# Marks of edges from padded f16 rows, and 48 instead of 64 accumulator rows to a group, in a graph layer on one core

## Chip, cores and metric

The kernel runs on one core of one Trainium2 chip. The metric is the device time of one execution in microseconds; the time before is the median of three runs, 2741.47 us (2724.73 to 2747.71).

## What is computed

One layer of a graph network over 12,500 nodes with 16 features and 400,000 edges, whose targets `dst` come sorted. Every edge carries 64 numbers of its own (`edge_attr_64`) and a weight.

```python
def _ref(feat, review_feat, edge_w, src_idx, dst_idx, W_node, W_review):
    h = feat @ W_node.T                       # 12500 x 16
    rf = review_feat @ W_review.T             # 400000 x 64 -> x 16
    m = (h[src_idx] + rf) * edge_w
    return jax.ops.segment_sum(m, dst_idx, num_segments=12500)
...
h = jnp.maximum(_layernorm(x, axis=-1), 0.0)
x = x + _ref(h, edge_attr_64, edge_weight1, src, dst, W_node, W_review)
```

## The kernel before, in words

**Tiling.** The edges are cut into 3125 tiles of 128 (an edge to a partition), and five tiles (J = 5, 640 edges) make a group; there are 625 groups. Since `dst` is sorted, the targets of one group lie close together: they fall into a window of WINDOW = 64 consecutive nodes that begins at the group's smallest target (`base_row`). `rel_t[128, 3125]` holds each edge's target minus that base, in float32. W_node and W_review are applied only at the very end, to the sums, so that what is summed per node are the 64 edge numbers and the 16 of `h`.

**The work of one group.** DVE makes the marks (`find_hits`, L746): a 128 x (5 x 64) array that is 1 where the edge's relative target equals the window's row. ACT multiplies them with the edges' weights (`weigh`, L545: five activations of 128x64, one for each tile). PE sums (L1005, L1014): for each tile one matrix product, with the edges' values as the loaded operand (128 x 80 or 128 x 96) and the weighted marks as the moving one (128 x 64); in float32 the trace shows two instructions for each. DVE adds the result into `acc`, at the columns of the group's window (L767, L775). The windows of neighbouring groups overlap, so the additions are in a chain (`acc_step`).

**Two kinds of groups.** In 250 "p" groups the 16 values of `h` for each edge come by a gather from HBM: POOL issues five indirect transfers for a group (L487), with eight buffers (`vals_p`, RP = 8). In 375 "s" groups they come by PE: `look_up` (L979) multiplies a table of `h` (split in two f16 parts) with one-hot columns that DVE made (L702), DVE chooses among blocks by masks (`choose`, L737 and L742), PE turns the result around (L987), and `unsort` (L993) brings it into the edges' order with permutations that DVE made from f16 rows padded to six (`make_perm`, L757: `edge_no[128,128,6]` against `pos_t[...,6]`). ACT copies that beside the edge numbers (L558).

**Stages and order.** The program of each engine is written out by hand, and engines meet through counting semaphores. After a start of about 165 us (transposes of the index rows by PE, a sort by DVE, clearing of buffers by POOL) come 16 steps of phase 0 (look-ups and p sums), then a loop of 14 iterations with 16 steps each, and a last phase without look-ups. In a step of the loop, PE does `look_up`, then `unsort` for the groups of the step, `sum_p`, and one or two `sum_s`; DVE does `choose` of the step before, `make_hot`, the addition of the p group, permutations, the first s addition, marks of a p group, the second s addition, marks of s groups; ACT copies the unsorted rows, then weighs a p group and the s groups. POOL waits, ahead of the five gathers of a p group, for the p sum that frees their buffer (`summed_p`), and does nothing else in the loop. SP issues the loads of the edge numbers and of the index rows. In the last phase, besides, DVE works out whether another pass over all edges is needed, and shifts `rel_t` and `base_row` for it (L906, L910); with the data of this case there is one pass.

Of the kernel before, what the change touches and what calls it, by code (L numbers as in the profile page):

```python
# [5 lines left out]
ALU = mybir.AluOpType  # L6
# [7 lines left out]
P = 128  # L14
J = 5
GROUP = J * P
WINDOW = 64
# [68 lines left out]
def bass_gnn_preln(  # L86
# [47 lines left out]
    with ExitStack() as ctx:  # L134
# [5 lines left out]

        acc = sb("acc", [FS, N + WINDOW])
        rel_t = sb("rel_t", [P, TILES])
        wgt_t = sb("wgt_t", [P, TILES])
# [35 lines left out]
        mid = sb("mid", [P, RS * J * (FS + WINDOW + WINDOW // 2)])  # L179
        vals_s = mid[:, 0:RS * J * FS].rearrange("p (s j f) -> p s j f", s=RS, f=FS)  # L180
        sel_s = mid[:, RS * J * FS:RS * J * (FS + WINDOW)].rearrange("p (s j w) -> p s j w", s=RS, w=WINDOW)
        hit_s = mid[:, RS * J * (FS + WINDOW):].bitcast(F16).rearrange("p (s j w) -> p s j w", s=RS, w=WINDOW)
        x_sb = mid[0:C, 0:NP * H].rearrange("p (i f) -> p i f", f=H)
        xc = mid[0:C, NP * H:2 * NP * H].rearrange("p (i f) -> p i f", f=H)
        sq = mid[0:C, 2 * NP * H:3 * NP * H].rearrange("p (i f) -> p i f", f=H)
# [3 lines left out]
        hit_p = sb("hit_p", [P, RH, J, WINDOW], F16)  # L189
# [7 lines left out]
        iota_i = sel_p[:, 0, 0:2, :].rearrange("p j w -> p (j w)").bitcast(I32)  # L197
        back_row = sel_p[:, 0, 2:4, :].rearrange("p j w -> p (j w)")
        stat = sel_p[0:C, 1:3].rearrange("p s j w -> p (s j w)")[:, 0:4 * NP].rearrange("p (k i) -> p k i", k=4)
# [6 lines left out]
        start_row = sb("start_row", [P, P])  # L206
        top_row = sb("top_row", [P, P])
        limit = sb("limit", [P, P])
# [7 lines left out]
        base_row = sb("base_row", [1, NG], I32)  # L216
# [34 lines left out]
        rel_done = sem("rel_done")  # L251
        span_done = sem("span_done")
# [13 lines left out]
        NEXT = 20  # L266
# [185 lines left out]
        def _(pool):  # L452
# [18 lines left out]
            nc.gpsimd.memset(w_cols[:], 0.0)  # L471
            nc.gpsimd.memset(pos_t[:], 0.0).then_inc(made, 1)
            nc.gpsimd.memset(acc[:], 0.0).then_inc(acc_step, 1)
# [22 lines left out]
        def _(act):  # L496
# [102 lines left out]
        def _(dve):  # L599
# [60 lines left out]
            link(nc.vector.tensor_scalar(start_row[:], iota[:], 98.0 / 128.0, 49.0 / 128.0, ALU.mult, ALU.add))  # L660
            link(nc.vector.tensor_tensor(start_row[:], start_row[:], back_row, ALU.subtract))
            link(nc.vector.tensor_scalar(start_row[:], start_row[:], 0.0, 1.0 / 256.0 - 0.5, ALU.max, ALU.add))
            link(nc.vector.tensor_scalar(start_row[:], start_row[:], ROUNDER, None, ALU.add))
            link(nc.vector.tensor_scalar(start_row[:], start_row[:], ROUNDER, None, ALU.subtract))
            link(nc.vector.tensor_scalar(top_row[:], width_row[:], float(-NA), float(CHUNKS), ALU.mult, ALU.add))
            link(nc.vector.tensor_tensor(start_row[:], start_row[:], top_row[:], ALU.min))
            link(nc.vector.tensor_scalar(start_row[:], start_row[:], float(P), None, ALU.mult))

            dve.wait_ge(span_in, 16)
            nc.vector.tensor_copy(base_row[:], span_row[:, 0, :])  # L670
# [27 lines left out]
            nc.vector.tensor_scalar(limit[:], width_row[:], 2.0, None, ALU.subtract)  # L698
# [12 lines left out]
            with dve.Fori(0, end) as ps:  # L711
# [33 lines left out]
                def find_hits(hit, tile):  # L745
                    return nc.vector.tensor_tensor(hit, iota[:, 0:WINDOW].unsqueeze(1).to_broadcast([P, J, WINDOW]),  # L746
                                                   rel_t[:, bass.ds(tile, J)].unsqueeze(2).to_broadcast([P, J, WINDOW]), ALU.is_equal)


                def hits_p(q, x):  # L750
                    find_hits(hit_p[:, x % RH], q * J).then_inc(hit_p_in, 1)
# [347 lines left out]
```

## Time and profile before

| what | value |
|---|---|
| median of three runs | 2741.47 us |
| the profiled execution's own time | 2724.56 us |
| its span (first to last instruction) | 2722.7 us |
| mean granted clock of PE | 0.788 |
| PE busy (matmuls) | 1997.1 us, 73% |
| PEld busy (weight loads, beside PE) | 1865.2 us, 69% |
| DVE busy | 1601.5 us, 59% |
| POOL busy | 1378.0 us, 51% |
| ACT busy | 908.4 us, 33% |

The profiled execution is one run, 16.9 us shorter than the median of the three. Busy shares are means over stages with different limits; the engines overlap. A group (line, engine, operation, tiles, shape) shows how often it ran, its busy time, the mean of one instruction, and how long the engine stood idle just ahead of it, with what ended that wait. In timelines each row is a run of equal instructions: start, duration, engine, line, count and, in brackets, the idle time before it. "issue" stands for idle time that no wait in the profile explains. A clock of 1.00 is 2.4 GHz for PE, 0.50 is 1.2 GHz.

### The profile page before, as it was taken

The page shows a single profiled execution, that of the slowest core. Times are in us where ns is not written, and L with a number is a line of the kernel's source. Part 1 is how long each engine was busy: PE and PEld are TensorE (multiplying, and loading weights), DVE is VectorE, ACT ScalarE, POOL GpSimd, SP SyncE. Part 2 cuts the span into 40 slices and gives each one's busy share as a digit, 9 for nine tenths or more (in the row PEclk, how much of TensorE's full clock was granted, in tenths as well). Part 3 has the DMA queues.
Part 4 walks back from the last instruction along what each step waited for, and adds up shares of the span by engine and source line. Part 5 has one row for each costly group of instructions (what it writes and reads, how often), then busy time and mean ns, then how long its engine had stood idle before and what let it go on. Part 6 is the DMA issues. An engine that isn't in the chain of part 4 may idle for free.

```text
span 2722.7 us, 75085 instructions
## 1 busy us (share of the span) xinstructions
PE 1997.1 (73%) x23874; PEld 1865.2 (69%) x23874; DVE 1601.5 (59%) x3975; ACT 908.4 (33%) x3561; POOL 1378.0 (51%) x1301
## 2 busy tenths in 40 slices
PE   1056677777878777787787777777777787777866
PEld 1046677776777777777777777777777777777765
DVE  6945555656555555565665555555565555656554
ACT  2021332333333333333433324333343333334333
POOL 3535545555455555555555554454555555555440
PEclk9578787888778778787887877878788887888755
DMA  3322223333232333233233333233333332333342
GB/s 111 43 64 60 58 67 68 81 68 78 67 71 67 78 69 72 63 70 84 66 72 81 67 68 77 67 70 67 69 81 67 78 74 64 81 75 78 69 64 42
DMA packets 512172, 191.43 MB, mean 70 GB/s; under 512 B 472234, under 2 KB 495359, under 8 KB 511479
## 3 DMA queue, kind: packets, MB, share of 16 engines
q1 hardware_dynamic: 469361, 173.64, 26.6%
q0 software_dynamic: 40000, 10.32, 4.0%
q8 instruction: 223, 3.65, 0.5%
q10 hardware_dynamic: 2368, 2.02, 0.3%
q14 instruction: 220, 1.80, 0.2%
HBM read 182.96 MB, written 2.89 MB: 68 GB/s over the span
## 4 chain that ended last, share of the span: by engine, by line
PE 65%; issue 21%; DVE 7%; another core or an unknown queue 2%; DMA 2%; ACT 2%; DVEq 1%; ACTq 0%; SPq 0%
PE found L979 34%; PE seg L1014 16%; PE seg L1005 8%; PE edge_h L993 4%; PE found L987 1%; DMA big<-in_dst_dram 1%; ACT mid L545 1%; DVE big L742 1%; DVE big L702 1%; DVE by_rank L652 1%; DVE big L652 1%; DVE big L653 1%; DVE by_rank L653 1%; DVE perm L757 1%
## 5 line engine op out<-in xcount | busy, mean ns | idle before, releaser
L487 POOL DMA_INDIRECT vals_p<-h_ext,idx_t x1250 | 1363.0, 1090 | 1257.8 <-PE seg L1005 872.3
L979 PE MATMUL found<-table,big 128*128 128x128 f16 (+4 forms) x15360 | 1082.2, 234 | 427.5 <-issue 388.3
L979 PEld LDWEIGHTS found<-table,big 128*128 128x128 f16 x15360 | 972.6, 112 | 522.6 <-issue 517.2
L545 ACT ACTIVATE sel_p<-hit_p,wgt_t 128x64 f32<-128x64 f16 x1250 | 325.5, 336 | 1321.6 <-DVE hit_p L746 671.8
L742 DVE COPY_PREDICATED big<-mask,found 125x128 f32<-125x128 uint8 x1440 | 433.5, 301 | 217.7 <-DVE big L742 14.3
L1014 PE MATMUL seg<-mid 128*96 128x64 f32 x3750 | 516.9, 314 | 49.9 <-ACT mid L558 26.3
L1014 PEld LDWEIGHTS seg<-mid 128*96 128x96 f32 x3750 | 496.6, 228 | 53.6 <-issue 44.0
L545 ACT ACTIVATE mid<-mid,wgt_t 128x64 f32<-128x64 f16 x1875 | 468.1, 333 | 14.5 <-DVE mid L746 14.5
L737 DVE TENSOR_TENSOR big<-found,mask 125x128 f32<-125x128 f32 x240 | 69.8, 291 | 536.2 <-PE found L979 384.4
L702 DVE TENSOR_SCALAR big<-low_all,own 128x2004 f16<-128x2004 f16 x484 | 344.0, 753 | 11.7 <-DMA low_all<-low_dram 11.7
L1005 PE MATMUL seg<-sel_p,vals_p 128*80 128x64 f32 x2500 | 310.5, 283 | 46.4 <-issue 45.7
L1005 PEld LDWEIGHTS seg<-sel_p,vals_p 128*80 128x80 f32 x2500 | 275.4, 195 | 60.3 <-issue 59.1
L993 PE MATMUL edge_h<-by_rank,perm 128*128 128x32 f16 x1875 | 173.4, 240 | 59.4 <-issue 44.9
L757 DVE TENSOR_TENSOR perm<-edge_no,pos_t 128x768 f16<-128x768 f16 x375 | 193.0, 547 | 0.0
L993 PEld LDWEIGHTS edge_h<-by_rank,perm 128*128 128x128 f16 x1875 | 135.6, 130 | 70.5 <-issue 58.9
L775 DVE SCALAR_TENSOR_TENSOR acc<-seg,count_s,acc 96x64 f32 x375 | 104.9, 280 | 111.0 <-issue 82.2
L746 DVE TENSOR_TENSOR mid<-iota,rel_t 128x320 f16<-128x320 f32 x375 | 168.5, 481 | 0.0
L767 DVE SCALAR_TENSOR_TENSOR acc<-seg,count_p,acc 80x64 f32 x250 | 68.9, 275 | 151.9 <-issue 150.1
L558 ACT COPY mid<-edge_h 128x160 f32<-128x160 f32 x375 | 91.9, 286 | 193.7 <-PE edge_h L993 156.4
L746 DVE TENSOR_TENSOR hit_p<-iota,rel_t 128x320 f16<-128x320 f32 x250 | 119.7, 479 | 3.3 <-issue 3.3
L564 ACT CAST by_rank<-found 128x1000 f16<-128x1000 f32 x30 | 29.8, 992 | 126.2 <-PE found L987 57.5
L940 PE MATMUL found<-ident,big 125*128 125x125 f32 x75 | 14.5, 359 | 58.2 <-ACT big L498 28.7
(128 smaller groups left out, 364.2 us busy)
## 6 DMA issues: line engine op xcount, KB each, us to landing
low_all<-low_dram SPq DMA_DIRECT2D x120, 501.0 KB
mid<-in_edge_attr_dram SPq DMA_DIRECT2D x375, 160.0 KB
vals_p<-in_edge_attr_dram SPq DMA_DIRECT2D x250, 160.0 KB
vals_p<-h_ext,idx_t POOLq DMA_INDIRECT x1250
big<-in_src_dram SPq DMA_DIRECT2D x1, 1562.5 KB
big<-in_dst_dram SPq DMA_DIRECT2D x1, 1562.5 KB
big<-in_edge_weight_dram SPq DMA_DIRECT2D x1, 1562.5 KB
h_ext<-mid SPq DMA_DIRECT2D x2, 781.2 KB
```

What stands on the lines that cost most here:

```text
L487: pool.indirect_dma_start(vals_p[:, q % RP, j, R:F], None, h_ext, bass.IndirectOffsetOnAxis(ap=idx_t[:, q * J + j:q * J + j + 1], axis=0), ...
L545: last = nc.scalar.activation(sel[:, j, :], hit[:, j, :], ACT.Copy, scale=wgt_t[:, bass.ds(tile + j, 1)])
L558: nc.scalar.copy(vals_s[:, g % RS, :, R:FS], edge_of(g).rearrange("p (q f) -> p q f", f=2 * H)).then_inc(h_placed, 1)
L702: return nc.vector.tensor_scalar(hot[:, k, a, :], low_all[:, k, :], own[:, a:a + 1], None, ALU.is_equal)
L742: nc.vector.copy_predicated(found_h[:, ranks, :], mask[:, b, ranks].unsqueeze(2).to_broadcast([C, RANKS, H]), of_digit[:, b]).then_inc(cho ...
L746: return nc.vector.tensor_tensor(hit, iota[:, 0:WINDOW].unsqueeze(1).to_broadcast([P, J, WINDOW]), rel_t[:, bass.ds(tile, J)].unsqueeze(2) ...
L757: nc.vector.tensor_tensor(perm[:, g % RS], edge_no[:], pos_t[:, bass.ds(u, 1), g, :].to_broadcast([P, P, J + 1]), ALU.is_equal).then_inc(p ...
L775: nc.vector.scalar_tensor_tensor(out=window, in0=seg_s(g), scalar=count_s[0:FS, 0:1], in1=window, op0=ALU.mult, op1=ALU.add).then_inc(acc_ ...
L979: last = nc.tensor.matmul(found[x % 2][:, r * P:r * P + n], hot[:, x // 2 % 2, a, col:col + P], rows, start=(a == 0 and part == 0), stop=( ...
L993: last = nc.tensor.matmul(edge_of(g)[:, q * 2 * H:(q + 1) * 2 * H], perm[:, g % RS, :, q], by_rank[:, :, :, g * J + q].rearrange("p i f -> ...
L1005: last = nc.tensor.matmul(seg_p(x), vals_p[:, slot, j, :], sel_p[:, x % RH, j, :], start=(j == 0), stop=(j == J - 1))
L1014: last = nc.tensor.matmul(seg_s(g), vals_s[:, g % RS, j, :], sel_s[:, g % RS, j, :], start=(j == 0), stop=(j == J - 1))
```

## The change

- WINDOW goes from 64 to 48: marks, weighted marks, PSUM results and additions have 48 columns for each tile.
- Marks are made from f16. A new array `rel_half[128, 625, 6]` holds `rel_t` in f16, a group's five tiles padded to six; `find_hits` compares it with the first 48 rows of `edge_no`, one operation of 128x288 (48 x 6) where there was one of 128x320 (5 x 64). The marks of a tile lie six elements apart then, and `weigh` reads them so.
- `rel_half` is cleared once by POOL ahead of `pos_t`, filled once by a cast on ACT, and written again by DVE after `rel_t` is shifted in the last phase; DVE asks once for `rel_halved` ahead of its loop.
- To make room, `base_row` moves into a spare partition of `acc` (`acc_raw`), `start_row` into `sel_p`, `sq` into `by_rank`, and `limit` goes: its −2 is folded into the row after.

```diff
-WINDOW = 64
+WINDOW = 48
...
+        acc_raw = sb("acc", [P, N + WINDOW])
+        acc = acc_raw[0:FS, :]
+        base_row = acc_raw[FS:FS + 1, 0:NG].bitcast(I32)
+        rel_half = sb("rel_half", [P, NG, J + 1], F16)
...
-        hit_p = sb("hit_p", [P, RH, J, WINDOW], F16)
+        hit_p = sb("hit_p", [P, RH, WINDOW, J + 1], F16)
...
+            nc.gpsimd.memset(rel_half[:], 0.0)
             nc.gpsimd.memset(pos_t[:], 0.0).then_inc(made, 1)
...
+            act.wait_ge(placed, FIRST_WGT)
+            nc.scalar.copy(rel_half[:, :, 0:J], rel_t[:].rearrange("p (g j) -> p g j", j=J)).then_inc(rel_halved, 1)
...
-                        last = nc.scalar.activation(sel[:, j, :], hit[:, j, :], ACT.Copy, scale=wgt_t[:, bass.ds(tile + j, 1)])
+                        last = nc.scalar.activation(sel[:, j, :], hit[:, :, j], ACT.Copy, scale=wgt_t[:, bass.ds(tile + j, 1)])
...
-            nc.vector.tensor_scalar(limit[:], width_row[:], 2.0, None, ALU.subtract)
...
-                def find_hits(hit, tile):
-                    return nc.vector.tensor_tensor(hit, iota[:, 0:WINDOW].unsqueeze(1).to_broadcast([P, J, WINDOW]),
-                                                   rel_t[:, bass.ds(tile, J)].unsqueeze(2).to_broadcast([P, J, WINDOW]), ALU.is_equal)
+                def find_hits(hit, group):
+                    return nc.vector.tensor_tensor(hit, edge_no[:, 0:WINDOW, :],
+                                                   rel_half[:, bass.ds(group, 1), :].to_broadcast([P, WINDOW, J + 1]), ALU.is_equal)
...
                         after(nc.vector.tensor_scalar(rel_t[:], rel_t[:], turn[:, 3:4], None, ALU.subtract))
+                        after(nc.vector.tensor_copy(rel_half[:, :, 0:J], rel_t[:].rearrange("p (g j) -> p g j", j=J)))
```

The order of the instructions on each engine stays but for the operations added and removed. On ACT, in the start, the cast takes its place between the weights' transposes and the copy of `w_cols`; before:

```order
L505 COPY wgt_t<-found 128x4x125 x6
L505 COPY wgt_t<-found 128x125
L518 COPY w_cols<-found 96x16
L522 CAST pos_t<-found 128x100x5 x3
L522 CAST pos_t<-found 128x75x5
```

and in the changed kernel:

```order
L510 COPY wgt_t<-found 128x4x125 x6
L510 COPY wgt_t<-found 128x125
L523 CAST rel_half<-rel_t 128x625x5
L525 COPY w_cols<-found 96x16
L529 CAST pos_t<-found 128x100x5 x3
```

One row came in, and nothing else changed places. On DVE, in a step of the loop, behind the look-up's choice, stand the p addition, two permutations, an s addition and the marks of a p group; before:

```order
L767 SCALAR_TENSOR_TENSOR acc<-seg,count_p,acc 80x64
L757 ISA
L757 TENSOR_TENSOR perm<-edge_no,pos_t 128x768
...
L775 SCALAR_TENSOR_TENSOR acc<-seg,count_s,acc 96x64
L746 ISA
L746 TENSOR_TENSOR hit_p<-iota,rel_t 128x320
```

and in the changed kernel:

```order
L773 SCALAR_TENSOR_TENSOR acc<-seg,count_p,acc 80x48
L763 ISA
L763 TENSOR_TENSOR perm<-edge_no,pos_t 128x768
...
L781 SCALAR_TENSOR_TENSOR acc<-seg,count_s,acc 96x48
L752 ISA
L752 TENSOR_TENSOR hit_p<-edge_no,rel_half 128x288
```

The places are the same; the shapes and the inputs of the marks are others.

## Rows read from the trace of the kernel before

**Rows 1.** page, part 4: the chain that ended last, share of the span by engine
```profile
PE 65%; issue 21%; DVE 7%; another core or an unknown queue 2%; DMA 2%; ACT 2%; DVEq 1%; ACTq 0%; SPq 0%
```

**Rows 2.** groups by line and shape: count | busy us, mean ns | idle before <-releasers
```profile
L487 POOL DMA_INDIRECT vals_p<-h_ext,idx_t x1250 | 1363.0, 1090 | 1257.8 <-PE seg L1005 872.3 <-issue 312.8 <-ACT rel_t L505 41.2
...
L757 DVE TENSOR_TENSOR perm<-edge_no,pos_t 128x768 f16<-128x768 f16 x375 | 193.0, 547 | 0.0
...
L746 DVE TENSOR_TENSOR mid<-iota,rel_t 128x320 f16<-128x320 f32 x375 | 168.5, 481 | 0.0
...
L737 DVE TENSOR_TENSOR big<-found,mask 125x128 f32<-125x128 f32 x240 | 69.8, 291 | 536.2 <-PE found L979 384.4 <-remote 150.0 <-issue 0.3
...
L1005 PEld LDWEIGHTS seg<-sel_p,vals_p 128*80 128x80 f32 x2500 | 275.4, 195 | 60.3 <-issue 59.1
...
L505 ACT COPY rel_t<-found 128x500 f32<-128x500 f32 x6 | 6.3, 1319 | 19.9 <-PE found L940 19.9
...
L498 ACT CAST big<-big 125x3200 f32<-125x3200 int32 x1 | 2.9, 2858 | 23.6 <-DMA big<-in_src_dram 23.6
```

**Rows 3.** timeline of PE, 1348 to 1371 us: start, us, instruction [idle before]
```profile
1348.80 3.41 PE L1014 MATMUL seg<-mid 128*96 128x64 f32 x20
1352.00 3.86 PE L979 MATMUL found<-table,big 128*128 128x128 f16 x42
...
1357.14 1.28 PE L979 MATMUL found<-table,big 128*128 128x128 f16 x20 [0.52 <-issue]
...
1358.55 0.90 PE L1005 MATMUL seg<-sel_p,vals_p 128*80 128x64 f32 x10
1359.28 1.86 PE L1014 MATMUL seg<-mid 128*96 128x64 f32 x20
...
1367.48 1.39 PE L979 MATMUL found<-table,big 128*128 128x128 f16 x17 [1.21 <-issue]
...
1370.65 0.69 PE L1014 MATMUL seg<-mid 128*96 128x64 f32 x3
```

**Rows 4.** timeline of POOL, the same stretch
```profile
1349.81 0.95 POOL L487 DMA_INDIRECT vals_p<-h_ext,idx_t  x1 [2.93 <-PE seg L1005]
...
1355.69 0.94 POOL L487 DMA_INDIRECT vals_p<-h_ext,idx_t  x1 [0.30 <-issue]
1360.25 0.95 POOL L487 DMA_INDIRECT vals_p<-h_ext,idx_t  x1 [3.62 <-PE seg L1005]
...
1365.54 0.95 POOL L487 DMA_INDIRECT vals_p<-h_ext,idx_t  x1 [0.30 <-issue]
```

**Rows 5.** stretches: us, busy PE, PEld, DVE, ACT, POOL, granted clock, DMA share, GB/s
```profile
1348.70:1352.00 3.30, 3.30 (x24) 3.30 (x22) 2.57 (x8) 0.00 (x0) 1.88 (x2) 0.50 0.26 56
...
1357.10:1359.20 2.10, 2.06 (x34) 2.08 (x35) 0.59 (x2) 2.10 (x10) 0.00 (x0) 1.00 0.04 4
...
1367.50:1370.50 3.00, 3.00 (x36) 3.00 (x36) 1.16 (x4) 1.90 (x8) 0.00 (x0) 0.61 0.49 110
...
2640.00:2700.00 60.00, 41.96 (x310) 40.40 (x310) 29.86 (x75) 29.35 (x124) 0.00 (x0) 0.50 0.19 42
```

**Rows 6.** timeline of PE in the last phase
```profile
2660.22 1.56 PE L1005 MATMUL seg<-sel_p,vals_p 128*80 128x64 f32 x10
2661.58 1.81 PE L1014 MATMUL seg<-mid 128*96 128x64 f32 x10
```

**Rows 7.** timeline of ACT in the start
```profile
128.58 0.58 ACT L522 CAST pos_t<-found 128x500 f16<-128x500 f32 x1 [64.56 <-PE found L940]
```

**Rows 8.** waits, 2640 to 2700 us: us in total, times, longest
```profile
PE seg L1014 <- ACT mid L558: 12.5, 7, 2.4
```

**Rows 9.** timeline of DVE at the end of the last phase
```profile
2701.22 0.28 DVE L775 SCALAR_TENSOR_TENSOR acc<-seg,count_s,acc 96x64 f32 x1 [3.10 <-PE seg L1014]
```

**Rows 10.** groups of weight loads, 1357.1 to 1361 us (clock 1.00)
```profile
L1005 PEld LDWEIGHTS seg<-sel_p,vals_p 128*80 128x80 f32 x10 | 0.8, 154 | 0.0
```

**Rows 11.** groups of weight loads, 2640 to 2700 us (clock 0.50)
```profile
L1005 PEld LDWEIGHTS seg<-sel_p,vals_p 128*80 128x80 f32 x50 | 7.1, 251 | 0.1
```

More of the change, by code:

```diff
@@ L194, in bass_gnn_preln @@
         h_rows = perm_raw[:, 0:CHUNKS * H]
-        iota_i = sel_p[:, 0, 0:2, :].rearrange("p j w -> p (j w)").bitcast(I32)
-        back_row = sel_p[:, 0, 2:4, :].rearrange("p j w -> p (j w)")
-        stat = sel_p[0:C, 1:3].rearrange("p s j w -> p (s j w)")[:, 0:4 * NP].rearrange("p (k i) -> p k i", k=4)
+        sel_flat = sel_p[:].rearrange("p s j w -> p (s j w)")
+        iota_i = sel_flat[:, 0:P].bitcast(I32)
+        back_row = sel_flat[:, P:2 * P]
+        start_row = sel_flat[:, 4 * P + 256:5 * P + 256]
+        stat = sel_flat[0:C, 2 * P:2 * P + 4 * NP].rearrange("p (k i) -> p k i", k=4)
         iota = sb("iota", [P, P])
@@ L251, in bass_gnn_preln @@
         rel_done = sem("rel_done")
+        rel_halved = sem("rel_halved")
         span_done = sem("span_done")
@@ L265, in bass_gnn_preln @@
         next_step = sem("next_step")
-        NEXT = 20
+        NEXT = 21
         top_done = sem("top_done")
@@ L657, in _ @@
             assert here is key_a
[L660 to L664, printed above, removed]
+            link(nc.vector.tensor_scalar(start_row, iota[:], 98.0 / 128.0, 49.0 / 128.0, ALU.mult, ALU.add))
+            link(nc.vector.tensor_tensor(start_row, start_row, back_row, ALU.subtract))
+            link(nc.vector.tensor_scalar(start_row, start_row, 0.0, 1.0 / 256.0 - 0.5, ALU.max, ALU.add))
+            link(nc.vector.tensor_scalar(start_row, start_row, ROUNDER, None, ALU.add))
+            link(nc.vector.tensor_scalar(start_row, start_row, ROUNDER, None, ALU.subtract))
             link(nc.vector.tensor_scalar(top_row[:], width_row[:], float(-NA), float(CHUNKS), ALU.mult, ALU.add))
[L666 to L667 removed]
+            link(nc.vector.tensor_tensor(start_row, start_row, top_row[:], ALU.min))
+            link(nc.vector.tensor_scalar(start_row, start_row, float(P), None, ALU.mult))
             dve.wait_ge(span_in, 16)
[L670 removed]
+            nc.vector.tensor_copy(base_row, span_row[:, 0, :])
             link(nc.vector.tensor_reduce(reach[:, 0:1], span_row[:, 1, :], AX.X, ALU.max))
@@ L897, in _ @@
                         after(nc.vector.tensor_scalar(turn[:, 4:5], turn[:, 0:1], -2.0, None, ALU.mult))
-                        after(nc.vector.tensor_scalar(turn[:, 5:6], turn[:, 6:7], -2000.0, None, ALU.mult))
-                        after(nc.vector.tensor_scalar(top_row[:], limit[:], turn[:, 5:6], None, ALU.add))
+                        after(nc.vector.tensor_scalar(turn[:, 5:6], turn[:, 6:7], -2000.0, -2.0, ALU.mult, ALU.add))
+                        after(nc.vector.tensor_scalar(top_row[:], width_row[:], turn[:, 5:6], None, ALU.add))
                         after(nc.vector.tensor_scalar(digit_now[:], digit0[:], turn[0:C, 4:5], None, ALU.add))
@@ L909, in _ @@
                 after(nc.vector.tensor_tensor(count_s[:], turn[:, 6:7], h_only[:], ALU.max))
-                after(nc.vector.tensor_scalar(base_row[:], base_row[:], turn[0:1, 3:4], float(N), ALU.add, ALU.min))
+                after(nc.vector.tensor_scalar(base_row, base_row, turn[FS:FS + 1, 3:4], float(N), ALU.add, ALU.min))
                 assert nxt[0] == NEXT, nxt
```

17 lines of the change are left out of this document (7 added, 10 removed).

## The prediction

> **What bounds the kernel now.** The chain of waits comes first. TensorE (PE) holds 65% of the span, and 21% is "issue": time in which an engine that the chain runs through waited for nothing that the profile shows [rows 1]. VectorE (DVE) has 7%, ScalarE (ACT) 2%. So the engines on which the change saves work, DVE and ACT, hold the end for less than a tenth of the time, and the question is what the "issue" time hangs on.
>
> The groups say who waits for whom [rows 2]. The gathers on GpSimd (POOL, L487) were idle before 1257.8 us, 872.3 of it for the p sums of PE (L1005). DVE, before it reads a look-up (L737), was idle 536.2 us, 384.4 of it for PE. DVE therefore runs ahead of PE, in the main loop at least.
>
> Two neighbouring steps of PE's timeline [rows 3] beside POOL's [rows 4] give the pattern. Call A the step from 1348.80 to 1359.28 (start of one run of s sums, L1014, to the next, 10.48 us) and B the one from 1359.28 to 1370.65 (11.37 us). In each, the s sums and some of the look-ups (L979) run; then PE stands still in short pieces marked "issue", until it starts again for good at 1357.14 and at 1367.48. Then come the rest of the look-ups, the unsorting and the p sum, the end of which lets POOL begin the next five gathers. PE starts again 7.33 us after the step's first gather in A (1357.14 − 1349.81) and 7.23 us after it in B (1367.48 − 1360.25). The 20 s sums took 3.41 us in A, at a clock of 0.50 [rows 5], and 1.86 in B, yet the restart moved by only 0.1 us. I read it as a lock between PE and POOL: p sum, about 1 us, first gather, 7.3 us, restart, rest of the step, p sum. Work that PE does before the restart only fills the stall. Work after the restart counts in full: from restart to the next s sums A took 2.14 us and B 3.17, and the granted clock there was 1.00 in A and 0.61 in B [rows 5]. The last piece of standing still ahead of it was 0.52 us in A and 1.21 in B [rows 3].
>
> **The change part by part.** *Marks on DVE.* 625 operations of 128x320 with float32 inputs, 481 ns, become 128x288 in f16. The nearest row is the f16 comparison of the same form, L757: 547 ns for 768 elements. In proportion that is 205 ns for 288, the lower bound; the upper is no gain, 481. A DVE operation of 128 elements takes 291 ns (L737), so short ones are not in proportion, and I take 300: 0.18 us saved, times 625 = 113 us of DVE time. In the main loop all of it lies beside PE: DVE already waits 384.4 us for PE's look-ups [rows 2]. There it is costed at nothing; without that cover one mark on the path of each of 224 steps would be −0.18 × 224 = −40 us.
>
> *Weights on ACT.* 3125 activations shrink from 64 to 48 elements; L498 moves 3200 elements in 2858 ns [rows 2], 0.89 ns each, so 14 ns less. But they now read every sixth f16 instead of neighbours. The worst row for a pattern that isn't contiguous is the copy to rel_t (L505), 1319 ns for 500 elements, 2.64 ns each [rows 2]: 1.75 ns an element more, or 84 for 48, net +70 ns. Between −14 and +70 I take −14, since L505 reads neighbours and writes far apart, while here the writes stay contiguous. In the loop ACT waits on DVE's marks or on PE; nothing either way.
>
> *Sums on PE.* 2500 instructions of p and 3750 of s move 48 columns instead of 64. At half clock (0.50 in A's sums and in the last phase, [rows 5]) an s sum takes 160 ns ((1352.00 − 1348.80)/20) and a p sum 136 ((2661.58 − 2660.22)/10) [rows 3, 6]. Both move 64 columns; they differ in the width of the loaded operand, 96 against 80, and 136/160 = 0.85 is near 80/96 = 0.83. So the load sets their pace, not the columns, and I take no gain; the other bound is a gain in proportion to the columns (a rival below). At full clock a p sum takes 73 ns ((1359.28 − 1358.55)/10).
>
> The Trainium skill ("TensorE: Matmul & The Clock Gate", section "LDWEIGHTS (loading the stationary operand)") gives columns/1.2 ns for a load, 67 ns for 80. That agrees with the 73 ns at full clock but not with the 136 at half; were the load 67 there too, the columns would fill the rest and cutting them would pay (rival 3). The measured ratio of 0.85 at equal columns speaks against it.
>
> *Additions on DVE* (625, 64 to 48 elements): some 10 ns each, beside PE like the marks. The order of all instructions on all five engines stays; only forms change, so no queue is moved past.
>
> *Start.* POOL clears rel_half (3750 f16) ahead of pos_t; its next work, the first gather, waits 41.2 us for rel_t [rows 2]. ACT gets one cast of 3125 elements, about 2.8 us by L498's 2858 ns for 3200, and then sits idle 64.56 us [rows 7]. Nothing, unless these idle times were gone; then 2.8 us of ACT and some 3 of POOL. One small DVE operation (limit) goes; I cost it at nothing.
>
> *Last phase.* Here no gathers run and the chain is DVE mark, 15 activations, copy, s sum: PE waits for the copy L558 7 times, 12.5 us in all [rows 8]. Each wait loses 0.18 (mark) + 15 × 0.014 (activations) = 0.39 us: −2.7 us; bounds −12.5 and, with +70 ns, 7 × (15 × 0.07 − 0.18) = +6. The new copy to rel_half at step 14, up to 2.9 us even at ACT's pace in L498, lies in an idle 3.10 us of DVE [rows 9]: 0; without that cover, its length.
>
> **The sum.** 2724.56 us of the profiled run − 2.7 = 2721.9. The profiled run lies 16.9 us under the median of the runs shown (2741.47), so against the median it is 2738.8; I say 2738. A measurement of this kernel can tell about 1% (27 us) from no change.
>
> **The rivals.** *1. Slower: the clock falls after the restart.* PE's sums get lighter, and no row of before shows if the clock that is granted next suffers. Its price: the weight loads of p sums mean 195 ns over all [rows 2], 154 at full and 251 at half clock [rows 10, 11], so 42% ((195 − 154)/(251 − 154)) run at half now. If all did: 58% × 2500 × (136 − 73) ns = +91 us. By steps: each that turns from the kind of A into the kind of B costs 0.89 us; it decides from 27/0.89 = 31 of 224 steps on. For it: the clock differs between steps that do the same work, so the balance is fine. Against it: the sums keep PE just as long, and slower s sums come before the restart, where they shorten the stall, as in A. It can also go the other way, more steps like A: −27 us from 31 steps.
>
> *2. Faster: gathers freed of DVE.* A gather takes 0.94 to 0.95 us undisturbed [rows 4] and 1.09 in the mean [rows 2]: 0.14 × 1250 = 180 us lost. If marks (300 us) and L757 (193 us) did that, the marks' part is 61%, and 38% of that goes with their time: −42 us. Against: the five gathers of A ended 6.82 us after the first's start (1355.69 + 0.94 − 1349.81) and B's 6.24, but the restart was no later for it (7.33, 7.23). The Trainium skill ("SBUF — State Buffer", section "Who interferes with whom") says that a DVE instruction with two SBUF inputs contends with a GpSimd instruction that reads SBUF; the mark is one of those before and after, and only its length falls.
>
> *3. Faster: the p sums shrink with the columns,* from 136 to 102 ns and 73 to 55: 2500 × (0.42 × 34 + 0.58 × 18) ns = −62 us. Against it stands the ratio 0.85 above.
>
> *4. Faster: DVE and ACT were on the path of the steps after all.* With 0.18 us of mark and 0.2 of activations for each of 224 steps, −85 us. The 384.4 us that DVE waits speak against it.
>
> *5. The strided read costs ACT +70 ns.* Some +6 us in the last phase, and 15 × 0.07 = 1.05 us at each of the 14 ends of an iteration, +15, if POOL does not cover it: no change that can be told.
>
> **How the numbers follow.** Forecast, no measurable change: 0.54. Rival 1 slower: 0.20, nearly all of it beyond +27 us; the same balance tipping to A: 0.06; rival 2: 0.08; rival 3: 0.04; rival 4: 0.04; rival 5: 0.04. Faster by over 1%: rivals 2 to 4 and the tip to A, 0.22. Slower by over 1%: 0.19. Within 1%: 0.59. The range runs from 2694 (rival 2's −42 and the small terms) to 2785 (half of rival 1's +91); past the low end lie rivals 3 and 4 (0.08), past the high end half of rival 1 (0.10).
>
> **What would show it.** Right: marks near 300 ns and L545 some 14 ns shorter; DVE's wait for PE at L737 up by about the 113 us saved; s and p sums at the same starts apart at equal clock (160 and 136 ns at half, 73 for p at full); restart still about 7.3 us after the first gather; the last phase shorter by 1 to 5 us. Wrong: mean weight load of p sums clearly over 195 ns (rival 1), or L487's mean well under 1090 ns together with an earlier restart (rival 2), or the p sums closer together at equal clock (rival 3). The forecast falls if the restart is not tied to the gathers but to something that DVE or ACT does; then steps shorten with the marks.

## The result, and the profile after

| | before | after |
|---|---|---|
| median of ten runs each, us | 2726.76 | 2807.36 |
| lowest and highest, us | 2708.31, 2747.71 | 2800.98, 2817.59 |
| profiled execution, span, us | 2722.7 | 2814.6 |
| mean granted clock of PE | 0.788 | 0.737 |

The change makes the kernel slower: ratio 1.0296, 95% interval 1.0263 to 1.033, some 81 us. The forecast was no change at 2738 us with a range up to 2785; the time lies outside it.

The page's busy times and chain after the change (the chain answers to [rows 1]):

```profile
PE 2110.0 (75%) x23874; PEld 1989.7 (71%) x23874; DVE 1486.1 (53%) x3975; ACT 944.2 (34%) x3562; POOL 1309.3 (47%) x1302
...
PE 65%; issue 20%; DVE 7%; another core or an unknown queue 3%; DMA 2%; ACT 1%; DVEq 1%; ACTq 0%; SPq 0%
```

The groups by line and shape after the change, with the columns of [rows 2] and answering to them:

```profile
L492 POOL DMA_INDIRECT vals_p<-h_ext,idx_t x1250 | 1291.1, 1033 | 1416.4 <-PE seg L1013 1032.2 <-issue 319.3 <-ACT rel_t L510 38.7
...
L552 ACT ACTIVATE mid<-mid,wgt_t 128x48 f32<-128x48 f16 x1875 | 486.6, 343 | 13.7 <-DVE mid L752 13.7
...
L1013 PEld LDWEIGHTS seg<-sel_p,vals_p 128*80 128x80 f32 x2500 | 284.3, 203 | 27.4 <-issue 24.9 <-ACT sel_p L552 1.3
...
L752 DVE TENSOR_TENSOR mid<-edge_no,rel_half 128x288 f16<-128x288 f16 x375 | 101.1, 298 | 2.3 <-issue 2.3
...
L743 DVE TENSOR_TENSOR big<-found,mask 125x128 f32<-125x128 f32 x240 | 69.7, 290 | 676.4 <-PE found L987 603.6 <-remote 72.7
```

The reader sees the saving that was meant: marks at 298 ns instead of 481, DVE 1486.1 us busy instead of 1601.5. It all went into waiting: DVE's wait for PE at the look-up rose from 384.4 to 603.6 us. ACT's activations did not get shorter; they take 343 ns instead of 333, so the strided read costs more than the 16 columns give. The gathers got shorter too, 1033 ns instead of 1090, and POOL's wait for the p sum rose from 872.3 to 1032.2 us. PE's chain share is the same 65%.

By the starts of the p sums in both traces (the last product of each), the start takes 166.4 us instead of 164.3, phase 0 136.7 instead of 136.0, the last phase (up to PE's last instruction) 94.1 instead of 95.6, and the loop 2407.3 instead of 2316.5: of the 91.9 us between the two profiled executions, 90.8 are the loop's. Its rows in stretches (columns as in [rows 5]), before, then after:

```profile
330.00:2590.00 2260.00, 1772.64 (x21559) 1662.73 (x21557) 1325.93 (x3482) 792.56 (x3173) 1190.68 (x1094) 0.81 0.32 72
```
```profile
330.00:2590.00 2260.00, 1807.24 (x20700) 1709.56 (x20699) 1167.48 (x3337) 792.86 (x3056) 1079.41 (x1051) 0.75 0.31 69
```

The clock in the loop fell from 0.81 to 0.75, which looks like the prediction's first rival. But where the time is lost inside an iteration speaks of something else. The length of a step by its place in the iteration (place x runs from the last product of p sum x to that of the next p sum), the mean of 14 iterations, in us:

```
place     0     1     2     3     4     5     6     7     8     9    10    11    12    13    14    15   sum
before  6.09 13.48 10.36  8.16 10.44 10.39 11.51 10.88 10.83 10.94 10.72 10.59  8.54  9.02 10.90 12.61 165.5
after   6.19 13.98 10.26 10.31 10.64 11.01 11.30 11.19 10.46 11.88 10.83 10.82 10.51 10.39  9.80 12.38 172.0
```

Of the 6.5 us lost in an iteration, 5.5 are at places 3, 12 and 13, of which place 14 gives 1.1 back. At place 3, 12 of 14 iterations of the kernel before have a step of 7.5 to 8.0 us, the other two 10.4 and 10.5; after the change all take 9.7 to 10.8. Steps as short as that did not follow the lock between PE and POOL that the prediction read from steps A and B. Here is one, at place 3 of the third iteration of the loop: timelines of POOL, of DVE (the marks of two s groups) and of PE, before.

```profile
665.14 0.95 POOL L487 DMA_INDIRECT vals_p<-h_ext,idx_t  x1 [3.82 <-PE seg L1005]
666.39 1.39 POOL L487 DMA_INDIRECT vals_p<-h_ext,idx_t  x1 [0.30 <-issue]
668.08 1.47 POOL L487 DMA_INDIRECT vals_p<-h_ext,idx_t  x1 [0.30 <-issue]
669.86 1.63 POOL L487 DMA_INDIRECT vals_p<-h_ext,idx_t  x1 [0.30 <-issue]
671.80 0.95 POOL L487 DMA_INDIRECT vals_p<-h_ext,idx_t  x1 [0.30 <-issue]
674.03 0.94 POOL L487 DMA_INDIRECT vals_p<-h_ext,idx_t  x1 [1.28 <-PE seg L1005]
```
```profile
669.79 0.88 DVE L746 TENSOR_TENSOR mid<-iota,rel_t 128x320 f16<-128x320 f32 x2
```
```profile
665.87 1.93 PE L979 MATMUL found<-table,big 128*128 128x112 f16 x36
...
668.73 1.32 PE L979 MATMUL found<-table,big 128*128 128x112 f16 x23 [0.51 <-issue]
670.44 0.36 PE L979 MATMUL found<-table,big 128*128 128x112 f16 x4 [0.39 <-issue]
670.63 0.79 PE L993 MATMUL edge_h<-by_rank,perm 128*128 128x32 f16 x10
671.24 0.89 PE L1005 MATMUL seg<-sel_p,vals_p 128*80 128x64 f32 x10
671.97 1.01 PE L1014 MATMUL seg<-mid 128*96 128x64 f32 x10
```

And the same step after the change:

```profile
681.08 0.94 POOL L492 DMA_INDIRECT vals_p<-h_ext,idx_t  x1 [3.78 <-PE seg L1013]
682.33 1.40 POOL L492 DMA_INDIRECT vals_p<-h_ext,idx_t  x1 [0.30 <-issue]
684.03 1.46 POOL L492 DMA_INDIRECT vals_p<-h_ext,idx_t  x1 [0.30 <-issue]
685.79 1.05 POOL L492 DMA_INDIRECT vals_p<-h_ext,idx_t  x1 [0.30 <-issue]
687.14 0.94 POOL L492 DMA_INDIRECT vals_p<-h_ext,idx_t  x1 [0.31 <-issue]
691.33 0.94 POOL L492 DMA_INDIRECT vals_p<-h_ext,idx_t  x1 [3.24 <-PE seg L1013]
```
```profile
685.73 0.51 DVE L752 TENSOR_TENSOR mid<-edge_no,rel_half 128x288 f16<-128x288 f16 x2
```
```profile
681.81 1.93 PE L987 MATMUL found<-table,big 128*128 128x112 f16 x36
...
684.63 1.49 PE L987 MATMUL found<-table,big 128*128 128x112 f16 x27 [0.51 <-issue]
685.95 0.22 PE L1001 MATMUL edge_h<-by_rank,perm 128*128 128x32 f16 x1
686.35 0.23 PE L1001 MATMUL edge_h<-by_rank,perm 128*128 128x32 f16 x1 [0.18 <-issue]
687.09 0.28 PE L1001 MATMUL edge_h<-by_rank,perm 128*128 128x32 f16 x2 [0.52 <-issue]
687.86 0.30 PE L1001 MATMUL edge_h<-by_rank,perm 128*128 128x32 f16 x2 [0.48 <-issue]
688.62 0.42 PE L1001 MATMUL edge_h<-by_rank,perm 128*128 128x32 f16 x4 [0.46 <-issue]
688.99 1.54 PE L1013 MATMUL seg<-sel_p,vals_p 128*80 128x48 f32 x10
690.33 1.80 PE L1022 MATMUL seg<-mid 128*96 128x48 f32 x10
```

Up to the second stall the two run alike: PE restarts 2.34 us after the second gather's start in the one (668.73) and 2.30 in the other (684.63). Then the marks of the s groups start just ahead of the fourth gather, 669.79 against 669.86, and 685.73 against 685.79. Long ones (0.88 us for two) go with a fourth gather of 1.63 us, short ones (0.51) with one of 1.05. In the kernel before PE starts again at 670.44 while this gather is still under way, runs through unsorting and p sum, and has the p sum done at 672.13, 0.33 us after the fifth gather's start. After the change PE goes in pieces of one, two and four instructions from 685.95 on, mostly some 0.75 us apart, and is free only at 688.62, half a microsecond after the fifth gather's end. In the whole loop 83 of 224 fourth gathers took 1.3 us or more before, and 10 after; 49 steps took less than 9.5 us before, 13 after. All of the 13, and 14 of the 49, are at place 0, the first step of an iteration; of the other 35 none is left.

A long fourth gather alone does not make a step short: at places 2, 5, 8 and 11 of the kernel before 48 of 56 were long, and no step was short. What goes with the short steps is when the fourth gather ends. At places 3 and 12 it ended 6.33 to 6.38 us after the first one's start in all 22 short steps (the second and third gathers are long there too, in both kernels); in the longer steps it ended within 5.8 us, and so it did in all steps after the change (places 0 and 13 aside in both). At place 13 the fourth gather takes 0.95 us: its ten short steps stand in the ten iterations in which the step at place 12 was short.

That is **theory C**: PE makes little way while gathers run one behind another; an opening late in the five (a gather that is held up, or a gap) lets it finish the step; the long marks made one at places 3 and 12 of an iteration, and the change closed it. I came to it only after the first four runs, which were made for **theory A** (rival 1: lighter sums lower the clock) against **B** (the f16 marks or ACT's strided read). Against C then stood ACT's slower reads alone (**D**), DVE's own work (**E**), and a stall that comes from PE's own instruction stream (**F**).

### The profile page after: what moved, and what is told of

It is laid out like the page before. It is cut to its first block, busy times and chain, and to the rows that moved or that the text cites. A ratio compares the mean times of both kernels' runs of the same rounds, so it can differ in the third digit from the quotient of the medians.

```text
span 2814.6 us, 75090 instructions
## 1 busy us (share of the span) xinstructions
PE 2110.0 (75%) x23874; PEld 1989.7 (71%) x23874; DVE 1486.1 (53%) x3975; ACT 944.2 (34%) x3562; POOL 1309.3 (47%) x1302
## 4 chain that ended last, share of the span: by engine, by line
PE 65%; issue 20%; DVE 7%; another core or an unknown queue 3%; DMA 2%; ACT 1%; DVEq 1%; ACTq 0%; SPq 0%
PE found L987 36%; PE seg L1022 16%; PE seg L1013 8%; PE edge_h L1001 4%; DMA big<-in_dst_dram 1%; DVE big L748 1%; PE found L995 1%; DVE big L708 1%; ACT mid L552 1%; DVE by_rank L659 1%; DVE big L659 1%; DVE big L660 1%; DVE by_rank L660 1%; DVEq L769 0%
## 5 line engine op out<-in xcount | busy, mean ns | idle before, releaser
L492 POOL DMA_INDIRECT vals_p<-h_ext,idx_t x1250 | 1291.1, 1033 | 1416.4 <-PE seg L1013 1032.2
L987 PE MATMUL found<-table,big 128*128 128x128 f16 (+4 forms) x15360 | 1194.5, 248 | 457.9 <-issue 419.8
L987 PEld LDWEIGHTS found<-table,big 128*128 128x128 f16 x15360 | 1081.6, 120 | 553.4 <-issue 549.6
L552 ACT ACTIVATE sel_p<-hit_p,wgt_t 128x48 f32<-128x48 f16 x1250 | 337.5, 345 | 1330.8 <-issue 730.1
L1022 PE MATMUL seg<-mid 128*96 128x48 f32 x3750 | 534.5, 317 | 44.2 <-issue 28.6
L552 ACT ACTIVATE mid<-mid,wgt_t 128x48 f32<-128x48 f16 x1875 | 486.6, 343 | 13.7 <-DVE mid L752 13.7
L743 DVE TENSOR_TENSOR big<-found,mask 125x128 f32<-125x128 f32 x240 | 69.7, 290 | 676.4 <-PE found L987 603.6
L1013 PE MATMUL seg<-sel_p,vals_p 128*80 128x48 f32 x2500 | 309.7, 285 | 23.1 <-issue 20.5
L781 DVE SCALAR_TENSOR_TENSOR acc<-seg,count_s,acc 96x48 f32 x375 | 98.9, 264 | 141.7 <-issue 114.6
L752 DVE TENSOR_TENSOR mid<-edge_no,rel_half 128x288 f16<-128x288 f16 x375 | 101.1, 298 | 2.3 <-issue 2.3
L752 DVE TENSOR_TENSOR hit_p<-edge_no,rel_half 128x288 f16<-128x288 f16 x250 | 74.1, 297 | 3.6 <-issue 3.6
```

Of the source, the lines that this page charges most:

```text
L492: pool.indirect_dma_start(vals_p[:, q % RP, j, R:F], None, h_ext, bass.IndirectOffsetOnAxis(ap=idx_t[:, q * J + j:q * J + j + 1], axis=0), ...
L552: last = nc.scalar.activation(sel[:, j, :], hit[:, :, j], ACT.Copy, scale=wgt_t[:, bass.ds(tile + j, 1)])
L752: return nc.vector.tensor_tensor(hit, edge_no[:, 0:WINDOW, :], rel_half[:, bass.ds(group, 1), :].to_broadcast([P, WINDOW, J + 1]), ALU.is_ ...
L781: nc.vector.scalar_tensor_tensor(out=window, in0=seg_s(g), scalar=count_s[0:FS, 0:1], in1=window, op0=ALU.mult, op1=ALU.add).then_inc(acc_ ...
L987: last = nc.tensor.matmul(found[x % 2][:, r * P:r * P + n], hot[:, x // 2 % 2, a, col:col + P], rows, start=(a == 0 and part == 0), stop=( ...
L1013: last = nc.tensor.matmul(seg_p(x), vals_p[:, slot, j, :], sel_p[:, x % RH, j, :], start=(j == 0), stop=(j == J - 1))
```

## Experiments

Ratios are against the kernel before, measured beside each run.

**Undo one part each.** First PE's columns. In the kernel before (the s sums alike; DVE adds 48 columns):

```diff
-    nc.tensor.matmul(seg_p(x), vals_p[:, slot, j, :], sel_p[:, x % RH, j, :], ...
+    nc.tensor.matmul(seg_p(x), vals_p[:, slot, j, :], sel_p[:, x % RH, j, 0:48], ...
```

> The kernel before, with float32 marks of 64 rows and weights of 64 as they were, but PE's sums move only the first 48 of the 64 weighted marks, and DVE adds 48. Theory A (the sums on PE that move fewer columns are what lowers the granted clock): about +3%, near 2807 us, clock near 0.74. Rival B (the f16 marks on DVE or their strided read on ACT are the cause): no change, near 2727 us, clock near 0.79.

2719.8 us, ratio 0.9986 (0.9944 to 1.0028): no change. Theory A falls here. The clock of this run's profile is 0.768, lower than before, at the same time.

Then the marks, in the changed kernel:

```diff
-    tensor_tensor(hit, edge_no[:, 0:WINDOW, :], rel_half[:, group, :] ..., is_equal)   # 128x288 f16
+    tensor_tensor(hit, iota[:, 0:WINDOW] ..., rel_t[:, tile:tile + J] ..., is_equal)   # 128x240 f32
```

> The changed kernel with 48 rows, but its marks made from float32 as before (128x240, tiles one behind the other, read without a stride by ACT). Theory A (columns of the sums): stays at about 2807 us, clock near 0.74. Rival B (f16 marks and strided read): falls back to about 2727 us, clock near 0.79.

2755.36 us, ratio 1.0105 (1.0023 to 1.0186): about two thirds of the loss is gone. Theory A had said 2807, B 2727. The run undoes two things at once, the f16 marks and ACT's strided read. These marks take 397 ns, between 298 and 481, and 33 steps are shorter than 9.5 us, between 13 and 49.

Then columns put back into the changed kernel's sums:

```diff
+def moved(tile, n):      # columns 0..n/2 and 48-n/2..48 of the weighted marks
+    return bass.AP(tile.tensor, tile.offset, [list(tile.ap[0]), [WINDOW - n // 2, 2], [1, n // 2]])
```

> The changed kernel with marks and weights of 48 rows, but PE's sums move 64 columns: columns 0 to 31 and 16 to 47 of the weighted marks, of whose sums DVE adds the 48 that are wanted. Only PE's work goes back to its old size. Theory A: back to about 2727 us (2700 to 2750), clock near 0.79, while the marks on DVE stay short. Rival B: stays at about 2807 us.

> As the run with 64 moving columns, but p sums move 80 (columns 0 to 39 and 8 to 47) and s sums 96 (every column twice), as many as the loaded operand has columns, so that the load should still set their pace (85 and 73 ns at full clock, 160 and 136 at half). Theory A: clock above 0.79 and the time below that of the kernel before, 2600 to 2700 us. Rival B: stays at about 2807 us or above it, as PE has more to do. If the columns set the pace of the sums after all, they get longer at equal clock and the time rises.

2841.26 us (ratio 1.0432, 1.0346 to 1.0517) and 2908.6 us (1.0686, 1.0598 to 1.0774). The clock went up (0.764, 0.795) and the time too: the opposite of theory A. The starts of sums lie 72 ns (p) and 85 ns (s) apart at full clock and 133 and 160 at half, the median in each of the traces with 48, 64 and 80 or 96 columns alike, so the columns did not lengthen the sums at either clock. In the second run some three quarters of such p intervals were at half clock (about half in the changed kernel); why the clock is lower just there is not settled here. PE's unexplained stalls ahead of look-up products grew with the columns, from 419.8 us in the changed kernel to 476.0 and 601.1. In these two runs DVE also reads each sum in two pieces; no run separates that.

**The length of the marks alone.** The same f16 marks by a slower operation:

```diff
-    tensor_tensor(hit, edge_no..., rel_half..., ALU.is_equal)
+    scalar_tensor_tensor(out=hit, in0=edge_no..., scalar=1.0, in1=rel_half..., op0=ALU.mult, op1=ALU.is_equal)
```

> The changed kernel, the same marks from the same f16 rows, but made by scalar_tensor_tensor (times 1, then equal) instead of tensor_tensor: about 470 ns instead of 297, near the 481 of the kernel before. Theory C: in the kernel before, the long marks of the s groups fall on a step's fourth gather and hold it up to 1.6 us; while a gather is held, PE isn't stalled and finishes its p sum, so that three of 16 steps take 7.7 us instead of 10.4; with short marks no gather is held and these steps take 10.4 us too. Then longer marks bring the short steps back: 2727 to 2760 us, although DVE does some 110 us more. Rival D: the loss comes from ACT, whose strided reads of the marks take 343 ns instead of 333: stays at 2807 us. Rival E: DVE's work counts in full: slower than 2807 us.

2791.0 us, ratio 1.0291 (1.0214 to 1.0368): against the kernel before as slow as the changed kernel (1.0296), although DVE works longer, and not the 50 to 80 us faster that I expected. In the trace, 447 ns of this operation go with a shorter gather than float32 marks of 397 ns do. At place 3 of the iteration the length of the fourth gather, its end after the first one's start (both in the mean of 14 iterations) and the steps below 9.5 us were:

```
kernel                marks              4th gather   its end   short steps
before, 48 columns    f32, 480 ns        1.62 us      6.33 us   14 of 14
before                f32, 481 ns        1.59 us      6.23 us   12 of 14
changed, f32 marks    f32, 397 ns        1.43 us      6.07 us   12 of 14
changed, slow marks   f16, 447 ns        1.23 us      5.91 us    2 of 14
changed               f16, 298 ns        1.07 us      5.74 us    0 of 14
```

The short steps go with the fourth gather's end, and not with the length of the marks. Over the whole loops of these five kernels and the two with more columns, places 0 and 13 aside, all 68 steps whose fourth gather ended 6.1 us or more after the first one's start were short, and 6 of the other 1304. E falls with this run: the marks alone put 93 us more on DVE, and the time did not rise. D it leaves open, since ACT reads with the stride here too.

**Fewer gathers.** This kernel leaves out four of the five gathers of each p group; their values are zero in the sums, and PE waits for the one that is left.

```diff
...
-    for j in range(J):
+    for j in range(1):
         pool.indirect_dma_start(vals_p[:, q % RP, j, R:F], None, h_ext, ...)
```

> The changed kernel with one of the five gathers of each p group left out of every five but the first (the h values of four tiles of five are zero, so these parts of the sums are missing). If PE's unexplained stalls belong to the gathers (theory C, and the lock between PE and POOL): the stalls go, a step takes PE's own 7 to 8 us, the whole 2000 to 2300 us. If the stalls have a cause of their own in PE's instruction stream (rival F): PE still stands still for some 2 us in a step and the time stays above 2600 us.

1923.72 us (ratio 0.7089, 0.7021 to 0.7157), even below what was expected. Waits of this run, us in total, times, longest:

```profile
POOL vals_p L493 <- PE seg L1014: 1457.7, 238, 95.4
...
PEld found L988 <- issue: 78.4, 49, 18.5
```

PE's unexplained stalls ahead of look-up loads are 78.4 us in 49 places, where the changed kernel has 549.6 us in 669. They belong to the gathers; F falls.

**A wait that holds POOL back.** Ahead of the fourth gather (in both kernels), then ahead of the third:

```diff
+    if j == 3 and RP <= q < SORTED * STEPS + RP - 1:
+        pool.wait_ge(found_in, ps * (SORTED * STEPS) + (q - RP + 2))
...
```

> The changed kernel, where POOL waits, ahead of the fourth of five gathers, for the end of PE's look-up of that step. If a pause of the gathers is what lets PE pass (theory C): PE finishes look-up, unsorting and p sum during the pause, steps of 10.4 us fall to 8 to 9.5, the whole below that of the kernel before, 2300 to 2650 us. If not (rivals D, F): the pause only delays the gathers, 2807 us or more.

> The same wait of POOL ahead of the fourth gather in the kernel before. Theory C: the steps that are not short already get shorter, 2300 to 2650 us, within 1% of the changed kernel with this wait, as the marks no longer decide who passes. Rivals D, F: 2727 us or more, and the changed kernel stays 3% behind it.

> The changed kernel, where POOL waits ahead of the third gather for the end of PE's look-up of that step. PE's first long stall came some 3.5 us after the p sum, during the second and third gathers; with these held back PE finishes its look-up without that stall and the p sum soon after, and POOL's next five need not wait: below 2727 us if PE's stalls come only from gathers under way; above 2807 us, as with the wait ahead of the fourth, if the wait itself costs more than it saves.

2862.95 (ratio 1.0554), 2836.15 (1.0456) and 2843.19 us (1.044): slower, all three. This form of an opening, tied to PE's progress, was a miss. POOL waited 973 us for PE's look-up in the first of them, and the trace shows that five gathers still run one behind another: the fourth and fifth of one step and the first three of the next follow 0.30 us apart (1304.38 to 1310.39 us, for one), now beside the next look-up. PE's unexplained stalls ahead of look-up products rose from 419.8 to 580.0 us.

**A short pause on POOL.** No wait for another engine, only four small operations that each wait for the one before:

```diff
     for j in range(J):
+        if j == 3 and q >= RP:
+            for i in range(4):
+                nc.gpsimd.memset(spare[:], 0.0).then_inc(paused, 1)        # 128x16
+                pool.wait_ge(paused, ps * (4 * (NQ - RP)) + ((q - RP) * 4 + i + 1))
...
         pool.indirect_dma_start(...)
```

> The changed kernel, whose short marks stay, with a pause on POOL ahead of the fourth of five gathers: four small memsets of a spare tile, each waiting for the one before, some 0.4 to 0.8 us. Theory C (it is the lateness of the end of the fourth gather that lets PE through in three steps of an iteration, and the long float32 marks were only what made it late): the steps at places 3, 12 and 13 of an iteration fall from 10.4 to about 8 us as in the kernel before, 2700 to 2770 us in all. If the float32 marks help PE in another way than through the gather: 2807 us or more, as the gathers only come later.

> The same pause ahead of the fifth gather instead of the fourth. Theory C: the fourth gather then runs where PE still stalls, but the pause behind it leaves PE the same time before the fifth: part of the gain or all, 2700 to 2800 us. Otherwise 2807 us or more.

> The same pause ahead of the third gather. Theory C with the pause as what counts, wherever it falls: a gain. If the place counts (PE must be let through late in the step, where look-up and unsorting end): no gain, 2780 to 2830 us.

Ahead of the fourth gather 2472.94 us, ratio 0.9065 (0.9004 to 0.9126); ahead of the fifth 2579.51 (0.9447, 0.9396 to 0.9498); ahead of the third 2510.63 (0.92, 0.9138 to 0.9262). The direction was theory C's, ahead of the third gather too, and the size far beyond it: with a pause in every step, and not at a few places in 16, an iteration takes 148.5 us instead of 172.0. POOL and PE at place 3 of the third iteration:

```profile
619.86 0.94 POOL L499 DMA_INDIRECT vals_p<-h_ext,idx_t  x1 [1.79 <-PE seg L1020]
...
622.35 1.01 POOL L499 DMA_INDIRECT vals_p<-h_ext,idx_t  x1 [0.30 <-issue]
623.36 0.12 POOL L496 MEMSET spare<- 128x16 f32 x1
...
625.09 0.95 POOL L499 DMA_INDIRECT vals_p<-h_ext,idx_t  x1 [0.81 <-POOL spare L496]
626.34 0.94 POOL L499 DMA_INDIRECT vals_p<-h_ext,idx_t  x1 [0.30 <-issue]
628.96 0.94 POOL L499 DMA_INDIRECT vals_p<-h_ext,idx_t  x1 [1.68 <-PE seg L1020]
```
```profile
620.12 2.13 PE L994 MATMUL found<-table,big 128*128 128x112 f16 x40
...
624.16 1.24 PE L994 MATMUL found<-table,big 128*128 128x112 f16 x22 [1.18 <-issue]
625.24 0.79 PE L1008 MATMUL edge_h<-by_rank,perm 128*128 128x32 f16 x10
625.85 0.88 PE L1020 MATMUL seg<-sel_p,vals_p 128*80 128x48 f32 x10
626.57 1.01 PE L1029 MATMUL seg<-mid 128*96 128x48 f32 x10
```

The gap between the third and fourth gather is 1.73 us (623.36 to 625.09) instead of 0.30. PE starts for good at 624.16, inside that gap, 4.30 us after the step's first gather instead of 7.3, and its p sum starts at 625.85, 5.99 us after it, instead of 7.91 (681.08 to 688.99).

The length of the pause, and pauses at several places:

> The same with one memset (about 0.9 us between the gathers, some 0.6 longer than without, near the hold of the long marks): 2700 to 2780 us if it stands for the float32 marks of the kernel before; 2807 if so short a pause does nothing.

> The changed kernel with two memsets ahead of the fourth gather (about 1.1 us between the end of the third gather and the start of the fourth, instead of 0.3). Theory C with the end of the fourth gather as the measure: between 2473 and 2807 us, near 2600 to 2750. If any opening does: 2473 us or less.

> The changed kernel with ten memsets instead of four ahead of the fourth gather (about 3.2 us instead of 1.7 between the end of the third gather and the start of the fourth). If the opening of 1.7 us is long enough: slower than 2473 us by up to 1 us a step, as POOL then needs 9.5 us: 2500 to 2700 us. If PE needs more time: faster than 2473 us.

> The changed kernel with the pause of four memsets ahead of the third and of the fifth gather. If PE needs several openings in a step (it was let through for some 60 pairs after each), better than one pause: below 2473 us, some 2300 to 2450. If POOL becomes the bound (5 gathers at 1.25 us, two pauses of some 1.6 us, about 9.5 us a step): 2500 us or more.

> The changed kernel with two memsets ahead of each of the last four gathers (each some 1.1 us between gathers instead of 0.3). If short openings do: PE hardly stalls, about 2300 to 2450 us. If an opening has to have a certain length: 2500 to 2800 us.

```
memsets ahead of the fourth gather     0        1        2        4        10
median, us                          2807.36  2543.53  2504.49  2472.94  2695.83
```

One memset of 0.1 us, with the gap that it brings (0.93 us instead of 0.30), gives 264 us, more than was expected, although the fourth gather's end moves only from 5.01 to 5.64 us after the first one's start (medians); so in paused kernels the end is not what decides. With ten, most of the gain is gone: from the first gather's start to the fifth's end POOL then takes 9.4 us (median, 7.7 with four), and it waits 101.0 us for p sums instead of 284.6; PE still leads the chain with 65%, so how the loss divides is not shown.

Pauses ahead of the third and fifth gather give 2627.18 us, and short ones ahead of each of the last four 2804.71, no gain at all. The trace of this last run shows that it isn't for want of openings: the stalls are gone, with all gathers in place. The chain by engine and two waits (us in total, times, longest):

```profile
POOL 50%; issue 39%; DVE 4%; POOLq 4%; DMA 1%; PE 1%; SPq 1%; ACT 0%; DVEq 0%; ACTq 0%
...
PE seg L1021 <- DMA vals_p<-h_ext,idx_t: 657.0, 201, 8.2
...
PEld found L995 <- issue: 58.6, 28, 19.0
```

Stalls ahead of look-up loads are 58.6 us in 28 places, where the changed kernel has 549.6 in 669. Instead, PE's p sums wait 657.0 us for gathers to land: POOL needs 10.3 us (median) for five gathers with their pauses, and a step takes 10.7. POOL now leads the chain, as it does with two pauses (50% too). A pause pays only as far as POOL has time to spare.

**The same pause in the kernel before.**

> The kernel before with the same four small memsets on POOL ahead of the fourth gather that brought the changed kernel to 2473 us. If the gathers are the only way by which the change loses (theory C), the pause takes the place of the long marks in both kernels, and this one is at 2440 to 2510 us, within 1.5% of 2473. If the change has another loss (ACT's strided read, fewer columns on PE), this one is faster by up to 3%: about 2400 us. If the change gains where the lock is broken, this one is slower, 2500 us or more.

2482.95 us, ratio 0.9083 (0.9005 to 0.916), beside 2472.94 (0.9065) for the changed kernel: within 0.5% of each other. Where the pause makes the opening, the change no longer loses. So the loss came by way of the gathers, as far as these runs can tell. D falls by the traces: in the loop (330 to 2590 us) PE waited 9.5 us for ACT before the change, and 1.2 us after it.

## Why the prediction was wrong

**The step that failed** is the cost of the marks on DVE: "In the main loop all of it lies beside PE ... There it is costed at nothing." The 0.18 us off each mark was indeed hidden from PE's path as work. But the length of the mark was itself doing something: it held the fourth gather (1.59 us against 1.07 at place 3), and with that it let PE through. I read the lock between PE and POOL from two steps that were both locked, and took it for all 224; 49 were not, and the 35 of them that are not at place 0 are where the change bites. With float32 marks, a third of the loss is left. A table of step lengths by place would have shown the three short ones ahead of time, and the rows of place 3 the long gather beside the marks.

**The gathers.** The price in rival 2 (gathers freed of DVE) was of the right kind: 57 ns × 1250 = 71 us came off the gathers, where I had 42. Its sign was wrong: shorter gathers, later p sums. The Trainium skill ("SBUF — State Buffer", section "Who interferes with whom") says that a DVE instruction with two SBUF inputs contends with a GpSimd instruction that reads SBUF. The trace agrees that marks and fourth gathers go together, 1.59 us against 1.07, but not all such instructions weigh alike: f16 marks of 447 ns go with 1.23 us, float32 ones of 397 ns with 1.43.

**Rival 1** came near in size by accident: +91 us forecast if all p sums fell to half clock, +81 measured. Its mechanism did not hold: 48 columns alone change nothing (0.9986), and 64 or more raise the clock and the time. The mean load of p sums rose only from 195 to 203 ns, 8% of the way from full to half clock, worth by estimate 0.08 × 2500 × 61 ns = 12 us. The lower clock of the loop goes with the lost short steps; what part of the remaining 2 us of an iteration (places 9, 5 and 1 above all) it costs has not been separated.

**What held.** Marks near 300 ns: 298. Restart 7.3 us after the first gather: the median over the locked steps (9.5 us and more) is 7.30 us before and 7.27 after, although the five gathers took 6.5 and 6.3. The sums' pace by the load: 72, 85, 133 and 160 ns at 48, 64 and more columns (rival 3 falls). The last phase shortened by 1.5 us where I had 2.7. The Trainium skill ("TensorE: Matmul & The Clock Gate", section "LDWEIGHTS (loading the stationary operand)") gives columns/1.2 ns for a load, by which 67 and 80 ns would be an estimate for 80 and 96 columns. That is near the 72 and 85 at full clock, while at half clock the measured 133 and 160 decide.

**What was mis-sized.** Weights on ACT: I took −14 ns out of −14 to +70; +10 was measured (343 against 333 ns), with the float32 marks of 48 rows, read without a stride, at 319, so that the 16 columns give the 14 that I took, and the stride, which I took at nothing, costs 24 ns. DVE's wait for PE rose by 219 us, not 113, as PE itself got later. The copy to rel_half at the end takes 3.41 us, more than the 2.9 I allowed, but DVE still waits 1.14 us for PE behind it. The start, costed at nothing, takes 2.1 us more; whose part that is, POOL's or ACT's, is not shown.

**Left open.** Why PE makes so little way while gathers follow one another, in pieces some 0.7 us apart, is not shown: the profile names no wait there. The loading of instructions does not stand out in the trace: between 330 and 2485 us of the kernel before, packets of the two instruction queues were under way in 13% of the time, and in 11% of PE's unexplained stalls. That it belongs to gathers that follow one another closely is shown by the run with one gather in five, and by the pauses ahead of each of the last four, where all are issued and the stalls are gone. Why a step is short when the fourth gather ends late, and why marks of 447 ns by one operation go with a shorter gather than marks of 397 by another, is not shown either; nor where the third of the loss goes that float32 marks do not give back.

## What to carry to other kernels

Ahead of calling saved engine time free, tabulate the lengths of the repeated steps by place: two kinds of steps in one loop mean that something decides a race, and work that is hidden by busy time can still set when another engine's work runs. Where an engine makes no way while another issues a series of gathers, try a short pause in the series: here one memset of 0.1 us in every step of the changed kernel gave 264 us, and four gave 334 us, the fastest version measured that leaves nothing out (2472.94 us, 9% under the kernel before). The pause must fit into the time that the paused engine has to spare: ahead of each of four gathers it took PE's stalls away and gained nothing, as POOL became the bound.

## What was not expected of the hardware

Slowing an engine made the kernel faster: with four idle memsets in a step POOL's own wait for p sums fell from 1032.2 to 284.6 us. With the same 23,874 matmuls, one gather in five (the other four left out) made the whole 1.46 times faster (1923.72 against 2807.36 us), and then DVE leads the chain with 37%. And more columns through PE at an unchanged pace of the sums raised the mean clock (0.737, 0.764, 0.795) and still cost 34 and 101 us.
